# One core, a mixture-of-experts stage: TensorE's tile step split into a shared part and a wide or narrow rest, with the branch at every tile

**Profiler page.** One profiled execution on the slowest core, in us unless ns is written; L12 is line 12 of the kernel. 1 busy time (PEld: TensorE's weight loads), 2 busy tenths in 40 slices (PEclk: granted clock), 3 DMA queues, 4 the chain that ended last, 5 costly groups with the idle time before them and its releaser, 6 DMA issues.

```text
span 708.1 us, 15666 instructions
## 1 busy us (share of the span) xinstructions
PE 642.2 (91%) x5098; PEld 555.4 (78%) x5098; DVE 478.0 (68%) x1242; ACT 308.0 (43%) x669; POOL 317.7 (45%) x292
## 2 busy tenths in 40 slices
PE   5699798899999999999999997967799999988883
PEld 5599776788788787887878876755699999988882
DVE  5067478577977879789787797778645544555551
ACT  1364044246335363353533631763345545555552
POOL 6350133342370742816518244174355444466674
PEclk9699999899999999999999998987999999999998
DMA  7550488001120110201101010061455544467764
GB/s 234 169 138 1 90 212 301 3 1 59 40 83 2 61 59 24 97 2 61 60 10 67 17 54 32 7 225 64 104 90 93 83 78 77 78 111 121 121 103 46
DMA packets 37211, 58.06 MB, mean 82 GB/s; under 512 B 5726, under 2 KB 31066, under 8 KB 36506
## 3 DMA queue, kind: packets, MB, share of 16 engines
q1 hardware_dynamic: 22434, 36.14, 17.1%
q0 software_dynamic: 14160, 20.13, 15.9%
q10 hardware_dynamic: 520, 0.51, 0.2%
HBM read 28.30 MB, written 27.42 MB: 79 GB/s over the span
## 4 chain that ended last, share of the span: by engine, by line
PE 74%; DVE 7%; issue 5%; ACT 3%; another core or an unknown queue 3%; DMA 3%; POOL 2%; SPq 1%; ACTq 0%; DVEq 0%; POOLq 0%
PE bank L1577 27%; PE bank L2054 18%; PE bank L1650 7%; PE bank L1620 4%; PE bank L1606 3%; PE bank L2070 3%; PE bank L577 2%; PE bank L1638 2%; PE bank L578 2%; PE bank L2044 2%; PE bank L560 1%; ACT banded L441 1%; DMA out<-y,token_at 1%; PE bank L1568 1%
## 5 line engine op out<-in xcount | busy, mean ns | idle before, releaser
L1937 POOL DMA_INDIRECT out<-y,token_at x71 | 111.1, 1565 | 89.8 <-SPq L1899 81.6
L925 POOL DMA_INDIRECT queue_d<-row,slot x56 | 56.5, 1009 | 129.1 <-DVE slot L1332 114.3
L2005 DVE SCALAR_TENSOR_TENSOR act_w<-relu,queue_rows 128x512 f32<-128x512 f32 (+1 forms) x71 | 44.6, 629 | 93.5 <-ACT relu L1954 47.3
L1577 PE MATMUL bank<-xt_hi,w_first 128*128 128x512 f32 x256 | 94.1, 413 | 0.0
L1577 PE MATMUL bank<-w_first,xt_hi 128*128 128x512 f32 x256 | 85.0, 414 | 3.7 <-DVE xt_lo L1160 3.6
L916 POOL TENSOR_TENSOR second_half<-second_half,q_inv 128x512 f32<-128x512 f32 x64 | 64.9, 1040 | 39.1 <-DVE q_inv L1179 39.0
L998 ACT ACTIVATE k_exps<-bank,k_negmax 128x512 f32<-128x512 f32 x64 | 44.2, 690 | 76.1 <-DVE k_negmax L1186 66.4
L990 ACT ACTIVATE second_half<-second_half 128x512 f32<-128x512 f32 x64 | 40.3, 632 | 72.6 <-DVE second_half L1170 54.8
L2054 PE MATMUL bank<-w_hi,a_hi 128*128 x214 | 65.9, 308 | 0.8 <-DVE a_lo L2011 0.4
L1954 ACT ACTIVATE relu<-bank 128x512 f32<-128x512 f32 (+1 forms) x71 | 35.4, 499 | 61.7 <-PE bank L2054 39.3
L1577 PEld LDWEIGHTS bank<-w_first,xt_hi 128*128 128x128 f32 x256 | 46.4, 193 | 19.7 <-issue 7.4
(11 more groups left out here) (224 smaller groups left out, 1600.5 us busy)
## 6 DMA issues: line engine op xcount, KB each, us to landing
queue_rows<-queue_d SPq DMA_DIRECT2D x71, 129.0 KB
store<-in_L_ffn_w SPq DMA_DIRECT2D x4, 1536.0 KB, 12.0
out<-res SPq DMA_DIRECT2D x8, 512.0 KB, 2.9
h_d<-store SPq DMA_DIRECT2D x6, 512.0 KB, 9.0
h_in<-h_d SPq DMA_DIRECT2D x6, 512.0 KB, 4.2
windows<-taps_d SPq DMA_DIRECT2D x4, 512.0 KB, 5.4
wqk<-in_L_attn_w_qkv SPq DMA_DIRECT2D x1, 2048.0 KB, 12.6
out<-y,token_at POOLq DMA_INDIRECT x71
```

Source lines behind the costliest of these rows:

```text
L925: pool.indirect_dma_start(out=queue_d, in_=row_of(b)[:, t, c, :], in_offset=None, out_offset=bass.IndirectOffsetOnAxis(ap=slot[:, TT * c + ...
L1577: last = nc.tensor.matmul(o, a, c, start=(n == 1), stop=(n == 3 * len(pairs)))
L1937: pool.indirect_dma_start(out=out, in_=y[:, j % RING, :], in_offset=None, compute_op=ALU.add, out_offset=bass.IndirectOffsetOnAxis(ap=toke ...
L2005: nc.vector.scalar_tensor_tensor(out=act_w[:, u % 2, 0:width], in0=relu[:, u % 2, 0:width], scalar=rows[:, u, DIM:DIM + 1], in1=relu[:, u ...
```

**Starting point.**

| | us |
|---|---|
| median of 3 runs (lowest, highest) | 708.27 (707.25, 709.06) |
| the profiled execution, its own time | 709.81 |
| span of its profile | 708.1 |
| granted TensorE clock over the span | 0.964 |
| PE busy (share of the span) | 642.2 (91%) |
| DVE busy | 478.0 (68%) |
| ACT busy | 308.0 (43%) |
| POOL busy | 317.7 (45%) |

**Reference program.**

```python
h = jnp.einsum('td,edw->tew', xf, W1e)      # xf: 4096 x 256, W1e padded to 512
h = jnp.square(jax.nn.relu(h))
y = jnp.einsum('tew,ewd->ted', h, W2e)
out = jnp.einsum('ted,te->td', y, combine)  # two weights a token, the others 0
```

**Change tried.** On TensorE, `up`, `act_turn` and `down` get a `part`. `up` part 0 makes columns 0 to 255 and part 1 columns 256 to 511 of a wide tile, each as six products; `act_turn` parts are two transposes each; `down` part 0 holds the first five products and part 1 the rest (seven in a wide tile, one in a narrow one). What both widths share is written once, ahead of a branch that now stands in every step; a wide tile's rest is `act_turn` part 1, `up` part 1, `down` part 1. New semaphores `up_more` and `act_more` count the second parts, and ScalarE and VectorE wait for them in wide tiles, where `act_high` and `act_low` now come first in the step. Their own branches stay at every second step.

```diff
+DOWN_SHARED = 5
 # ScalarE, a step
         def step(words, turn, u, width):
             j = turn * SLOTS + u
+            if 1 <= j <= TILES and width == MAXW:
+                act_high(j - 1, u + 1, width)
             if j < TILES:
                 take_relu(j, u, width)
             if j + AHEAD < TILES:
-                x_high(j + AHEAD, u)
-            if 1 <= j <= TILES:
+                x_high(j + AHEAD, u, width)
+            if 1 <= j <= TILES and width == NARROW_W:
                 act_high(j - 1, u + 1, width)
...
         def take_relu(j, u, width):
-            need(act, up_done, j + 1)
+            need(act, up_more if width == MAXW else up_done, j + 1)
...
 # TensorE
+        def up(j, u, e, part):
+            if part == 0:
+                need(pe, x_lo_ready, j + 1)
+                need(pe, act_ready, j - 1)
+            w = bass.ds(e * MAXW + NARROW_W * part, NARROW_W)
...
+        def act_turn(j, u, part):
+            if part == 0:
+                need(pe, act_ready, j + 1)
+                need(pe, a_lo_ready, j - 1)
+            for f in range(2 * part, 2 * part + 2):
...
+        def down(j, u, e, part, wide=False):
+            if part == 0:
+                need(pe, a_lo_ready, j + 1)
+                need(pe, y_ready, j - 1)
...
+            for f in range(FC if wide else 2):
...
+            products = products[:DOWN_SHARED] if part == 0 else products[DOWN_SHARED:]
...
-        def step(words, turn, u, width):
-            j = turn * SLOTS + u
+        def shared(words, j):
+            turn, u = j // SLOTS, j % SLOTS
             if AHEAD <= j < TILES:
-                up(j, u, expert_at(words, j), width)
+                up(j, u, expert_at(words, j), 0)
             if j + AHEAD < TILES:
                 x_turn(j + AHEAD, u, (u + AHEAD) % SLOTS, turn + (u + AHEAD) // SLOTS)
             if 1 <= j <= TILES:
-                act_turn(j - 1, u + 1, width)
+                act_turn(j - 1, u + 1, 0)
...
             if 2 <= j <= TILES + 1:
-                down(j - 2, u, expert_at(words, j - 2), width)
+                down(j - 2, u, expert_at(words, j - 2), 0)
+
+        def wide_rest(words, j):
+            u = j % SLOTS
+            if 1 <= j <= TILES:
+                act_turn(j - 1, u + 1, 1)
+            if AHEAD <= j < TILES:
+                up(j, u, expert_at(words, j), 1)
+            if 2 <= j <= TILES + 1:
+                down(j - 2, u, expert_at(words, j - 2), 1, wide=True)
+
+        def narrow_rest(words, j):
+            if 2 <= j <= TILES + 1:
+                down(j - 2, j % SLOTS, expert_at(words, j - 2), 1)
...
-            later_turns(pe, words, step)
+            for j in range(EARLY + AHEAD, TILES + AHEAD):
+                if j % SLOTS == 0 and j < TILES:
+                    words[j // SLOTS] = word_at(pe, j // SLOTS)
+                shared(words, j)
+                with pe.If(wide_now(words, j - j % TURN)):
+                    wide_rest(words, j)
+                with pe.Else():
+                    narrow_rest(words, j)
```

More of the change, by code:

```diff
@@ L1834, in experts @@
         "act_turned", "a_hi_ready", "a_lo_ready", "down_done", "y_ready", "may_add"))
-    row_used, sp_passed = (sem(n) for n in ("row_used", "sp_passed"))
+    row_used, sp_passed, up_more, act_more = (sem(n) for n in ("row_used", "sp_passed", "up_more", "act_more"))
     added = [sem(f"added{i}") for i in range(RING)]
@@ L1849, in word_at, with wide_now @@
         return engine.value_load(table.word_of[0:1, n:n + 1], min_val=0, max_val=EXPERTS ** SLOTS - 1)
+    def wide_now(words, first):
+        oldest = first - AHEAD
+        return ((words[oldest // SLOTS] >> (3 * (oldest % SLOTS))) & (EXPERTS - 1)) < WIDE
     def later_turns(engine, words, step):
@@ L1860, in later_turns @@
                     words[n] = word_at(engine, n)
-            with engine.If(((words[oldest // SLOTS] >> (3 * (oldest % SLOTS))) & (EXPERTS - 1)) < WIDE):
+            with engine.If(wide_now(words, first)):
                 for j in range(first, first + TURN):
@@ L1944, in scalar_program, with x_high @@
     def scalar_program(act):
-        def x_high(j, u):
+        def x_high(j, u, width):
             need(act, x_turned, j + 1)
-            need(act, up_done, j - 1)
+            need(act, up_more if width == MAXW else up_done, j - 1)
             nc.scalar.activation(x_hi[:, u % 2], bank[u % 2][:, 0:DIM], ACT.Copy).then_inc(x_hi_ready, 1)
         def take_relu(j, u, width):
-            need(act, up_done, j + 1)
+            need(act, up_more if width == MAXW else up_done, j + 1)
             need(act, act_ready, j - 1)
@@ L1957, in act_high @@
         def act_high(j, u, width):
-            need(act, act_turned, j + 1)
+            need(act, act_more if width == MAXW else act_turned, j + 1)
             need(act, down_done, j - 1)
@@ L1984, in high @@
         def high():
-            x_high(0, 0)
-            x_high(1, 1)
+            x_high(0, 0, MAXW)
+            x_high(1, 1, MAXW)
         return high, program
@@ L2003, in square @@
             need(dve, relu_ready, j + 1)
-            need(dve, act_turned, j - 1)
+            need(dve, act_more if width == MAXW else act_turned, j - 1)
             nc.vector.scalar_tensor_tensor(out=act_w[:, u % 2, 0:width], in0=relu[:, u % 2, 0:width],
@@ L2015, in step @@
             j = turn * SLOTS + u
+            if 1 <= j <= TILES and width == MAXW:
+                act_low(j - 1, u + 1, width)
             if j < TILES:
@@ L2046, in x_turn @@
             last.then_inc(x_turned, 1)
[L2048 to L2069, removed]
+        def up(j, u, e, part):
[3 more added lines that the diff above has]
+            w = bass.ds(e * MAXW + NARROW_W * part, NARROW_W)
+            products = []
+            for k in range(KC):
+                a, b = (x[:, u % 2, P * k:P * k + P] for x in (x_hi, x_lo))
+                hi, lo = (w1_parts[k][:, n, w] for n in range(2))
+                products += [(a, hi), (a, lo), (b, hi)]
+            for n, (x, c) in enumerate(products):
+                last = nc.tensor.matmul(bank[2 + u % 2][:, NARROW_W * part:NARROW_W * part + NARROW_W], x, c,
+                                        start=(n == 0), stop=(n == len(products) - 1))
+            last.then_inc((up_done, up_more)[part], 1)
@@ L2070, in act_turn @@
+        def act_turn(j, u, part):
[3 more added lines that the diff above has]
+            for f in range(2 * part, 2 * part + 2):
                 last = nc.tensor.transpose(bank[4 + u % 2][:, P * f:P * f + P], act_w[:, u % 2, P * f:P * f + P],
                                            ident[:])
[L2072 to L2077, removed]
-            hi, lo = (w[:].rearrange("p c n -> p (c n)") for w in (w2_hi, w2_lo))
[L2079 to L2082, removed]
+            last.then_inc((act_turned, act_more)[part], 1)
@@ new lines, in down @@
+        def down(j, u, e, part, wide=False):
+            if part == 0:
+                need(pe, a_lo_ready, j + 1)
+                need(pe, y_ready, j - 1)
+            hi, lo = (w[:].rearrange("p c n -> p (c n)") for w in (w2_hi, w2_lo))
+            products = []
+            for f in range(FC if wide else 2):
+                at = bass.ds(e * (FC * DIM) + f * DIM, DIM)
+                a, b = (x[:, u % 2, P * f:P * f + P] for x in (a_hi, a_lo))
+                products += [(a, hi[:, at]), (a, lo[:, at]), (b, hi[:, at])]
+            products = products[:DOWN_SHARED] if part == 0 else products[DOWN_SHARED:]
+            for n, (a, w) in enumerate(products):
+                last = nc.tensor.matmul(bank[6 + u % 2][:, 0:DIM], a, w, start=(part == 0 and n == 0),
+                                        stop=(part == 1 and n == len(products) - 1))
+            if part == 1:
+                last.then_inc(down_done, 1)
@@ L2114, in first_up @@
             for j in range(AHEAD):
-                up(j, j, expert_at(words, j), MAXW)
+                up(j, j, expert_at(words, j), 0)
+                up(j, j, expert_at(words, j), 1)
         def program():
@@ L2121, in program @@
                     words[1] = word_at(pe, 1)
-                step(words, j // SLOTS, j % SLOTS, MAXW)
-            later_turns(pe, words, step)
+                shared(words, j)
[3 more added lines that the diff above has]
+                    words[j // SLOTS] = word_at(pe, j // SLOTS)
+                shared(words, j)
+                with pe.If(wide_now(words, j - j % TURN)):
+                    wide_rest(words, j)
+                with pe.Else():
+                    narrow_rest(words, j)
         return turn, first_up, program
```

**Predicted.** TensorE was taken to set the expert stage's pace. The sum was 708.3 + 2.3 (wide steps) + 5 (narrow branches) + 0.5 (wide branches) = 716 us; the prediction was 715 us, range 701 to 724.

**Effect.** Change in run time: +0.75%.

The kernel after the change takes 713.17 us (median of 10 runs, 710.15 to 716.70) against 708.02 us before (706.70 to 709.57, 10 runs): a ratio of 1.0075 with a 95% interval of 1.0054 to 1.0096, so 5.2 us slower. The profiled execution took 711.48 us, its span is 709.8 us.

What follows compares the result with a forecast made beforehand.

Steps and rivals of the forecast that it cites:

- Narrow steps, forecast +5 us: TensorE, 33 narrow tiles: a branch at every tile stalls 0.45 us a tile against 0.3, +5 us.
- The prediction's other way: Short jumps hide behind queued products; narrow tiles at GpSimd's 1.86 us lose 9 us: 701 us; faster by over 0.3%: 0.3.
- Wide steps, forecast +2.3 and +0.5 us: About 38 wide tiles: +0.06 us a step, +2.3 us; queue no longer hides branches, -1 to +4, about +0.5 us.
- the second turn: Wide tiles: turn cut in two, so a second product follows transposes, taking 0.21 us instead of 0.114, +0.09.
- The loop of relu, square and turn: Wide tiles: up's second half, relu, square, turn and products close a loop of about 3.5 us, leaving squares little slack.

**Why the time was forecast nearly right, and one of its steps was wrong.**

The forecast was 715 us and slower; 713.17 us was measured, 5.2 us more than before (ratio 1.0075, interval 1.0054 to 1.0096). That the sum came close is luck: 5 us forecast for more branches in narrow tiles did not come, and 4.7 us at the start and at the end of the expert stage, which were forecast unchanged, stood in for them.

The main cause of the outcome is the new order of TensorE's work, not the number of branches. The start of the expert stage, the wide steps and the tail behind TensorE grew by 2.9, 3.3 and 1.8 us, and narrow steps gave 3.0 back. (Steps are cut at the token transposes, which in a wide step stand 0.7 us earlier than before; the start's loss and the narrow gain are each 0.7 us larger than this.) The first ten steps have no branch in either kernel, so the start's loss cannot be one of branches. A branch at every step in the old order costs 0.9 us by medians (708.60 against 707.73, ratio 1.0016, interval 1.0000 to 1.0033). And in the new order most of the loss went when one product of the second matmul instead of five stood ahead of the branch, so that a wide tile's second halves of the turn and of the first product come four products earlier: 709.33 us (ratio 1.0013, interval 0.9996 to 1.0031).

- **Narrow steps, forecast +5 us, were 3.0 us shorter. This is the step that failed.** The forecast gave each tile 0.45 us of stall for its own branch, instead of 0.3 us for half of a shared one. But the stall of a branch is no such constant. With a branch at every step in the old order, twice as many as before, 31 narrow steps took 71.78 us against 70.66; after the change they took 68.41. Before, steps of 1.82 us without a stall and of mostly 2.4 to 2.7 us took turns; after, nearly every step took about 2.05 us. The prediction's other way, short jumps wholly hidden behind queued products and 1.86 us a tile, had the sign of this step right and not its mechanism: with one product ahead of the branch instead of five, 19 narrow steps took the same 40.5 to 40.6 us, and a tile did not come down to 1.86 us. What sets the usual stall stays open; the length of the jump is not shown to. With 32 never-executed transposes put into the wide rest, narrow steps execute what they did and jump farther. 31 of them took 78.14 us and the kernel 729.54, but six long steps carry 8.9 of the 9.7 us over 68.41, and the other 24 narrow ones took 52.2 us against 51.7.
- **About half of the time of such long steps can be traced.** In the kernel with the dead transposes and in the one with both bodies written out in full TensorE has eleven stalls of over 0.7 us in narrow tiles that are not at a step's first product and wait for no other engine. They make some 5 of 9.7 us in the one and 4 of 9.8 us in the other, and all eleven ended 1.27 to 1.61 us behind the end of an instruction packet's transfer. That the fetch is their cause is likely from this fixed distance; the usual stall at a branch had no such distance. The Trainium skill, page "Runtime: NRT & Kernel Launch", section "Instruction fetch mechanics", says that instructions are fetched in sequence in blocks of 256 (16 KiB) and that a taken branch out of the window that is held waits for a fetch. The traces agree: each packet has 16,384 bytes, and 59 were fetched before, 53 after, 69 with the dead code.
- **Wide steps, forecast +2.3 and +0.5 us, were 3.3 us longer: the size was nearly right, its reasons were not.** The usual step went from 3.42 to 3.46 us to 3.49, about 1.5 us in 30. The forecast charged the second turn for this, since the first product behind transposes takes 0.20 to 0.21 us. But this product starts only 0.03 us behind the last transpose, and the two together take 0.23 us, as two products do (after the change one wide step has its last transpose at 600.41 us, the first product at 600.43 and the second at 600.63), so the extra turn cost nothing. What grew is the distance of 256-column products in wide steps, from 0.115 us on average to 0.118, at a granted clock of 1.00 in both; why is open. The loop of relu, square and turn, which the forecast feared, never held TensorE up in these 30 steps. The rest is mostly the load of a table word every eighth step, 0.5 us each, three times, which the prediction did not name. With both bodies in full and one branch for two steps it showed as well (4.25 to 4.29 us); with one product ahead of the branch and 17 behind it, these long steps were gone and 30 steps took 104.30 us.
- **The start of the expert stage, forecast unchanged, was 2.9 us longer.** In every trace ScalarE does nothing for several us until 23.3 to 23.7 us behind the last batch's first turn. Before, relu of tile 2 was done by then; after, it stands behind the high part of tile 1's squares, and so behind the pause. TensorE waited 5.43 us for the squares and then ran at the lower of its two clock levels, 1.2 GHz: products came every 0.21 us instead of 0.118, and the granted clock of 500 to 505 us was 0.65 where it was 1.00. By an estimate from these distances, the 18 transposes and products up to 503.4 us took 1.8 us more than at the upper level. With the old order in the first four steps alone the start took 39.19 us (40.38 after, 37.44 before) and the kernel 710.96 us, a difference from 713.17 that is not clear of noise by itself. With one product ahead of the branch the pause fell in two pieces, TensorE waited 2.31 us, and the start took 37.36 us. What makes the pause was not found; the profile puts it down to something outside the core's own engines, and no run removed it.
- **The end, forecast unchanged, was 1.8 us longer.** GpSimd adds a tile every 1.86 us at best, before the change too, and longer when it waits for earlier adds to land. After the change it adds nearly without a gap from 676.95 us on and begins its last add 4.0 us behind the start of TensorE's last product, not 2.15. So 1.8 of the 3.0 us gained in narrow tiles were given back here. No run tried this apart, but all eight traces agree: where 31 narrow steps took 70.66 us or more (five traces), the last add began 2.1 to 2.4 us behind that product, and where they took 68.2 to 68.4 us (three traces), 3.6 to 4.0 us.

TensorE's wait at the start, after the change and then with one product ahead of the branch:

```profile
499.48 0.69 PE L2078 MATMUL bank<-ident,act_w 128*128 128x128 f32 x2 [5.43 <-DVE act_w L2013]
```

```profile
498.07 0.48 PE L2078 MATMUL bank<-ident,act_w 128*128 128x128 f32 x2 [2.31 <-DVE act_w L2013]
```

GpSimd's last adds, before and then after the change:

```profile
697.61 1.55 POOL L1937 DMA_INDIRECT out<-y,token_at  x1 [0.30 <-SPq L1899]
699.47 1.56 POOL L1937 DMA_INDIRECT out<-y,token_at  x1 [0.30 <-issue]
```

```profile
676.95 1.56 POOL L1943 DMA_INDIRECT out<-y,token_at  x1 [2.88 <-SPq L1905]
...
695.66 1.55 POOL L1943 DMA_INDIRECT out<-y,token_at  x1 [0.30 <-issue]
697.52 1.56 POOL L1943 DMA_INDIRECT out<-y,token_at  x1 [0.30 <-SPq L1905]
699.39 1.55 POOL L1943 DMA_INDIRECT out<-y,token_at  x1 [0.30 <-issue]
701.25 1.56 POOL L1943 DMA_INDIRECT out<-y,token_at  x1 [0.30 <-issue]
```

Left open besides: why the parts of the kernel with one product ahead of the branch sum to 3.2 us over before in its trace while its median is 1.6 us over. Its later narrow steps wait for adds to land, which may vary from one execution to the next.

**What to carry to other kernels.**

Code that a run-time branch passes over is not free though it is never executed: with more of it in the way, more instruction packets were fetched and TensorE stalled for longer. So writing what both sides share once can be worth more than making branches rare: the same order with both bodies in full took 725.66 us, with the shared part written once 713.17 us. When work is reordered on one engine, go through the places where the pipeline is not yet full; the order that kept TensorE busy in the middle put relu behind a pause at the start. And a gain on the engine that seems to set the pace ends where the next one's distance begins, here 1.86 us of GpSimd an add.

**What the runs showed of the hardware.**

- Code that is never executed cost time: with 32 transposes under a false condition in the rest that narrow steps jump over, 31 narrow steps took 78.14 us against 68.22 on the same chip, though they execute the same. The kernel took 729.54 us against 713.03, but 5 us of this are in the wide steps, which also execute one branch more.
- Eleven stalls of TensorE in two kernels ended 1.27 to 1.61 us behind the end of a 16,384-byte instruction packet. Most packets came without a stall: the kernel after the change had 11 in its 31 narrow steps and no such stall.
- The load of one word into a register of TensorE's sequencer showed as about 0.5 us in wide steps with 13 products and two transposes without a wait ahead of it (steps of 3.94 to 4.05 us among steps of 3.49), and as nothing with 17 products. In narrow tiles a step with a load was 0.6 us longer than its neighbours after the change (2.60 to 2.70 us).
- After 5.43 us without a product, TensorE's products came 0.21 us apart instead of 0.118 for about 3.5 us (granted clock 0.65 from 500 to 505 us). After 2.31 us in the kernel with one product ahead of the branch they did so too. A wait of 2.41 us about 10 us earlier, ended at 487.66 us, left the clock at 1.00, so the length of the last wait alone does not tell. Before the change, with waits of at most 0.96 us from 495 to 505 us, it stayed at 1.00.
